# The final layernorm and residual of a transformer layer: the second half on VectorE, scale and shift read from PSUM

## What was changed

The loop over the two halves is written out. The statistics of the second half are computed on VectorE right after the broadcast of the first half, and before the first half's passes. The second half's scale and shift are broadcast into psA, which is free by then, and are read from there by VectorE with no copy to SBUF. All three passes of the second half are on VectorE, and only the third waits for the load of the residual.

```diff
-            out_store = {}
-            for nt in range(NT):
-                if nt == 1:
-                    p.wtd("y", out_store[0])
-                    xl = p.dma("y", "x2ld", lambda en, n_=nt: en.dma_start(
-                        out=x2s[:], in_=x2_scr[:, :, n_ * 512:(n_ + 1) * 512]))
-                else:
-                    xl = xl0
-                if nt == 0:
-                    p.wt("t", sV, vsave)
-                    vr = stats_math()
-                else:
-                    vr = stats_math(from_sb=st_ss2)
-                sr = bcast_rb(vr)
-                eng = "v" if nt == 0 else "g"
-                p.wt(eng, sS, sr)
-                p.wtd(eng, xl)
-                if nt == 1:
-                    p.wt("g", sV, prev_vout)
-                p.dat(eng, lambda en, n_=nt: en.tensor_tensor(
-                    tmpf[:], vd[:, :, n_ * 512:(n_ + 1) * 512], bcast_ap(rbc, DC, 512), ALU.mult))
-                p.dat(eng, lambda en: en.tensor_tensor(tmpf[:], tmpf[:], bcast_ap(bbc, DC, 512), ALU.add))
-                vout_ = p.dat(eng, lambda en: en.tensor_add(x2s[:], x2s[:], tmpf[:]))
-                p.wt("y", p.dsem[eng], vout_)
-                out_store[nt] = p.dma("y", "outst", lambda en, n_=nt: en.dma_start(
-                    out=out_h[:, :, n_ * 512:(n_ + 1) * 512], in_=x2s[:]))
-                prev_vout = vout_
+            p.wt("t", sV, vsave)
+            vr0 = stats_math()
+            sr0 = bcast_rb(vr0)
+            p.wt("v", sT, sT.n)
+            vr1 = stats_math(from_sb=st_ss2)
+            p.wt("t", sV, vr1)
+            p.dat("t", lambda en: en.matmul(psA[:, 0:512], ones_r[:], st_r[:], start=True, stop=True))
+            tA = p.dat("t", lambda en: en.matmul(psA[:, 512:1024], ones_r[:], st_b[:], start=True, stop=True))
+            p.wt("v", sS, sr0)
+            p.wtd("v", xl0)
+            p.dat("v", lambda en: en.tensor_tensor(
+                tmpf[:], vd[:, :, 0:512], bcast_ap(rbc, DC, 512), ALU.mult))
+            p.dat("v", lambda en: en.tensor_tensor(tmpf[:], tmpf[:], bcast_ap(bbc, DC, 512), ALU.add))
+            v0 = p.dat("v", lambda en: en.tensor_add(x2s[:], x2s[:], tmpf[:]))
+            p.wt("y", sV, v0)
+            out_store = {0: p.dma("y", "outst", lambda en: en.dma_start(
+                out=out_h[:, :, 0:512], in_=x2s[:]))}
+            p.wtd("y", out_store[0])
+            xl1 = p.dma("y", "x2ld", lambda en: en.dma_start(
+                out=x2s[:], in_=x2_scr[:, :, 512:1024]))
+            p.wt("v", sT, tA)
+            rA = bass.AP(psA, 0, [[1024, 128], [0, DC], [1, 512]])
+            bA = bass.AP(psA, 512, [[1024, 128], [0, DC], [1, 512]])
+            p.dat("v", lambda en: en.tensor_tensor(tmpf[:], vd[:, :, 512:1024], rA, ALU.mult))
+            p.dat("v", lambda en: en.tensor_tensor(tmpf[:], tmpf[:], bA, ALU.add))
+            p.wtd("v", xl1)
+            v1 = p.dat("v", lambda en: en.tensor_add(x2s[:], x2s[:], tmpf[:]))
+            p.wt("y", sV, v1)
+            out_store[1] = p.dma("y", "outst", lambda en: en.dma_start(
+                out=out_h[:, :, 512:1024], in_=x2s[:]))
```

## The computation

```python
x = x + _layernorm(attn(_layernorm(x), Wq, Wk, Wv, Wo))
x = x + _layernorm(ffn(_layernorm(x), gate_w, up_w, down_w, gate_s, up_s, down_s))
# ffn: out = (silu(x @ gate_w.T * gate_s) * (x @ up_w.T * up_s)) @ down_w.T * down_s
# _layernorm(v): (v - mean) / sqrt(var + 1e-5) over the last axis
# x is (2, 4096, 2048) float32, the inner width of the ffn is 5632
```

## Where the time went without the edit

| | |
|---|---|
| time, median of 2 runs | 4279.64 us (4226.39 to 4332.89) |
| profiled execution, its own time | 4226.78 us |
| its span, slowest core (core 1) | 4225.2 us |
| spans of the 8 cores | 4182.4 to 4225.2 us |
| mean granted TensorE clock, core 1 | 0.871 |
| PE busy | 3134.8 us (74%) |
| VectorE (DVE) busy | 1344.6 us (32%) |
| ScalarE (ACT) busy | 714.1 us (17%) |
| GpSimd (POOL) busy | 404.6 us (10%) |

### Profiler output for the unedited kernel

The page is one execution under the profiler, slowest core; times in us unless marked ns, Lnnn a source line. Parts: engine busy times, 40 slices in busy tenths (PEclk is TensorE's granted clock), DMA queues, the critical chain, the costliest instruction groups (busy, mean ns, idle before and its releaser), DMA issues.

```text
span 4225.2 us, 34411 instructions; the slowest of 8 cores (4182.4 to 4225.2 us)
## 1 busy us (share of the span) xinstructions
PE 3134.8 (74%) x12480; PEld 1161.7 (27%) x12480; DVE 1344.6 (32%) x1249; ACT 714.1 (17%) x720; POOL 404.6 (10%) x287
## 2 busy tenths in 40 slices
PE   5562678988888956888888887635888888688870
PEld 1110233433333422111111112202333333233320
DVE  3674614645545546222222221252000000000022
ACT  2221000000000000444444442110000000000000
POOL 0000000000000000333333331000000000000004
PEclk9775889999999978888888888867999999899985
DMA  5663921011111172011111103222333333333323
GB/s 165 192 180 100 153 55 59 35 58 54 55 59 54 42 122 72 18 40 40 40 40 40 40 11 81 39 105 55 60 60 62 60 66 63 84 55 57 60 35 119
DMA packets 183204, 294.30 MB, mean 70 GB/s; under 512 B 6656, under 2 KB 121344, under 8 KB 180864
## 3 DMA queue, kind: packets, MB, share of 16 engines
q0 software_dynamic: 44352, 102.77, 14.7%
q1 hardware_dynamic: 138688, 189.34, 14.4%
HBM read 323.54 MB, written 71.30 MB: 93 GB/s over the span
## 4 chain that ended last, share of the span: by engine, by line
PE 65%; DVE 13%; DMA 10%; ACT 5%; issue 3%; POOL 2%; another core or an unknown queue 1%; POOLq 0%; SPq 0%; ACTq 0%; DVEq 0%
PE psA L159 23%; PE psB L159 19%; PE psD L159 8%; PE psC L159 7%; PE psE L159 6%; DMA xa<-xctx 2%; ACT esb L547 2%; DMA lns<-ln_scr 2%; POOL esb L557 2%; DVE hdn L748 1%; DVE lno L273 1%; DVE lno L271 1%; ACT gt L745 1%; DMA lnq<-ln_scr 1%; DMA wos<-wo 1%
## 5 line engine op out<-in xcount | busy, mean ns | idle before, releaser
L159 PE MATMUL psA<-h,gsb 128*128 128x512 bf16 x1408 | 331.8, 396 | 158.0 <-DVE hdn L748 127.9
L159 PE MATMUL psA<-lns,wk_sb 128*128 128x512 bf16 x1024 | 243.6, 399 | 148.9 <-DMA lns<-ln_scr 90.5
L557 POOL TENSOR_TENSOR esb<-esb,mask_sb 128x1024 bf16<-128x1024 bf16 x128 | 271.0, 2117 | 803.7 <-ACT esb L547 803.7
L159 PE MATMUL psB<-h,usb 128*128 128x512 bf16 x1408 | 311.1, 379 | 0.0
L557 DVE TENSOR_TENSOR esb<-esb,mask_sb 128x1024 bf16<-128x1024 bf16 x128 | 104.9, 819 | 569.9 <-ACT esb L547 569.9
L748 DVE SCALAR_TENSOR_TENSOR hdn<-psB,us_sb,gt 128x1024 bf16<-128x1024 f32 x44 | 56.5, 1283 | 720.9 <-ACT gt L745 720.9
L159 PE MATMUL psD<-wv_sb,lns 128*128 128x512 bf16 x1024 | 235.6, 384 | 22.4 <-DMA wv_sb<-wv 22.4
L159 PE MATMUL psE<-esb,ones_c 128*1 128x512 bf16 x768 | 244.7, 402 | 0.0
L159 PE MATMUL psD<-esb,vsb 128*128 128x512 bf16 x512 | 160.6, 396 | 111.5 <-POOL esb L557 79.7
L159 PE MATMUL psC<-wv_sb,lns 128*128 128x512 bf16 x1024 | 235.2, 383 | 10.7 <-DMA wv_sb<-wv 10.7
L159 PEld LDWEIGHTS psA<-h,gsb 128*128 128x128 bf16 x1408 | 139.5, 101 | 351.3 <-issue 207.2
(11 more groups left out here) (153 smaller groups left out, 3130.0 us busy)
## 6 DMA issues: line engine op xcount, KB each, us to landing
xa<-xctx SPq DMA_DIRECT2D x8, 4096.0 KB, 27.6
gsb<-wg POOLq DMA_DIRECT2D x44, 512.0 KB, 5.2
usb<-wu POOLq DMA_DIRECT2D x44, 512.0 KB, 7.1
dsb<-wd POOLq DMA_DIRECT2D x32, 704.0 KB, 6.2
ln_scr<-lno SPq DMA_DIRECT2D x10, 2048.0 KB, 11.4
lns<-ln_scr SPq DMA_DIRECT2D x8, 2048.0 KB, 11.0
k_scr<-kout SPq DMA_DIRECT2D x128, 128.0 KB, 1.8
v_scr<-vout SPq DMA_DIRECT2D x32, 512.0 KB, 2.7
```

The lines of the kernel that those rows point to most:

```text
L159: en.matmul(o, l, r, start=a, stop=z))
L557: en.tensor_mul(b[:], b[:], m)))
```

## Forecast, written ahead of the run

The prediction took the serial chain after the last down-projection matmul as what the change shortens: 38.6 - 5.7 = 33 us less, final store landing at 4192 against 4225.2, plus a small offset, 4194 us; range 4165 to 4238 us.

## Timing with the edit

The edit saved 0.86% of the run time.

| | before | after |
|---|---|---|
| ratio of the times, after to before | | 0.9914, 95% interval 0.9883 to 0.9945 |
| profiled execution, its own time | 4226.78 us | 4183.96 us |
| span of the slowest core | 4225.2 us (core 1) | 4182.3 us (core 7) |
| spans of the 8 cores | 4182.4 to 4225.2 us | 4151.9 to 4182.3 us |
| mean granted clock, the 8 cores | 0.871 to 0.876 | 0.876 to 0.877 |

The kernel became 0.86% faster (0.55% to 1.17%), some 36 us of 4227 (23 to 49 us). In about half of all executions of either kernel the cores of one die run at a lower clock and the time is some per cent longer, so the plain medians (4375.8 us of 12 runs after, 4250.01 us of 10 before) say nothing of the change, and the ratio leaves those executions out.

A forecast was written before the change was run, and what follows sets the result against it.

The forecast's parts named there:

- 38.6 us gained behind the reload: Tail, after the x2s reload: 47.3 us of GpSimd passes becomes 8.7 us of VectorE, 38.6 us less.
- 5.7 us lost to the second half's statistics: Tail, before the first half's passes: statistics moved ahead hold VectorE to about 4116.4, adding 5.7 us to the chain.
- The two hidden passes: Tail, second half's first two VectorE passes: about 17.5 us, hidden under store and reload with some 10 us to spare.
- The transfers: Tail, first half's store and the reload of x2s: taken to last 27.3 us together.
- The way to a slower time: PE work, 65% of the chain: granted clock 0.85 instead of 0.871 adds some 68 us, about 4261 us.

## Review

### Why the prediction was right, and the two parts of the gain

**The main cause.** The kernel is 0.86% faster because its serial tail, counted from the first copy of the statistics after the last large matmul to the end, is 32 us shorter: 129.0 us before and 96.9 us after on the slowest cores, 128.0 and 95.5 us in the median of the eight. Before, three GpSimd passes of 15.75, 15.76 and 15.66 us stood behind the reload of the residual; after, one VectorE pass of 8.69 us does, and the two others run while the first half is stored and the residual reloaded. The prediction had 33 us: 38.6 us gained behind the reload (three GpSimd passes replaced by one VectorE pass) less 5.7 us lost to the second half's statistics, which now come first. Both terms were borne out, so it was right by its mechanism and not only by its number.

**It is two parts, and neither does it alone.** With only the engine changed, all three passes still behind the reload, the median tail was 107.2 us: 20.8 us less than before. With only the order changed, two GpSimd passes beside the transfers, it was 114.0 us: 14.0 us less. With both, and the statistics where they had been, it was 91.4 us: 36.6 us less. So the order is worth 14.0 us on GpSimd, where the three passes run on without a gap and end last. On VectorE the difference is 107.2 - 91.4 = 15.8 us, but the 91.4 us kernel also reads scale and shift from PSUM: VectorE waited 4.07 us for that broadcast, against 5.54 us for the first half's with its two ScalarE copies, and VectorE ends last there. Some 1.5 us of the 15.8 is therefore the missing copies and 14.3 us the order; this is an estimate, since no run changed the order alone on VectorE.

**The early statistics cost time, as predicted.** The prediction charged 5.7 us for computing the second half's scale and shift ahead of the first half's passes. In the profile after, the first pass starts 4105.73 - 4085.42 = 20.3 us into the tail, against 4110.73 - 4096.20 = 14.5 us before: 5.8 us. With the statistics put back behind those passes the slowest core's tail fell from 96.9 to 91.4 us, and the median by 4.1 us. The median fell by less than 5.8 us because VectorE then needs 28.8 us for statistics, broadcast and two passes, while store and reload take 27.0 us in the median (26.1 to 28.5 us). So this one part of the change is a loss: it takes the statistics out of a shadow that was only 1.8 us too short in the median core, and puts them on the path. The prediction named the cost, but did not say that the change would be faster without this part.

**The two hidden passes.** The prediction said that the 17.5 us of the second half's first two passes fit under store and reload with some 10 us to spare. On the slowest core VectorE idled 11.03 us before the third pass, with the reload as releaser. It allowed for a slower read from PSUM; there was none (8.69 us with the broadcast operand in PSUM and in SBUF alike).

**The transfers.** Store and reload were taken as 27.3 us, unchanged. From the store's issue to the first operation that waited for the reload they took 28.5 us on the slowest core after, against 27.6 us before; these 0.9 us are what the gain of 32.1 us lacks of the 33. They go with the core and not with the passes that now run beside the transfers: in the median core the pair took 26.7 us before, 27.1 us with three VectorE passes all behind the reload, and 27.0 us after. The median tail fell by 32.5 us.

**The time of the whole.** The forecast of 4194 us is 0.9922 of the 4226.78 us of the profiled execution before; the measured ratio is 0.9914 (0.9883 to 0.9945). The profiled execution after took 4183.96 us, 10 us less than forecast, and these 10 us come from ahead of the tail: the slowest core reached the tail at 4096.2 us before and at 4085.4 us after, in code that the change does not touch. With that code unchanged, the median core reached it at 4077.9 us before, 4066.0 us after, and 4078.1, 4066.6 and 4084.0 us in the three experiments, and within one execution the eight cores spread by 30 to 42 us there. So the nearness of 4194 to any one execution is in part luck, and this is why a range of 73 us was given for a change known to a few us. What moves the head was not tested.

**The clock.** The way to a slower time was priced at a granted clock of 0.85, about 4261 us. It did not come in the profiled executions: in all five the mean clock of a core was 0.871 to 0.878. Nor does the clock make the gain. From 0 to 4045 us it was 0.88 to 0.89 on every core, before and after; in the tail it was 0.50, the lower of TensorE's two levels (1.2 and 2.4 GHz), from 4100 to 4150 us on every core of both. A shorter tail therefore raises the mean by itself.

**What the pages say of the passes.** The Trainium skill, in "VectorE: DVE Perf Modes", section "The TRN2 errata", gives (N+151)/0.96 ns for an fp32 `tensor_tensor`, checked there at N = 512 and 2048. Worked out for N = 8192 that is an estimate of 8691 ns, and the traces show 8692 ns.

The Trainium skill, in "VectorE: DVE Perf Modes", section "The perf-mode tier table", gives `tensor_tensor` double rate for bf16 in SBUF and single rate for fp32 or with any PSUM operand. The trace agrees for the PSUM operand (8687 ns); for a bf16 with an fp32 operand in SBUF, which that table does not list, it shows the same rate (8693 ns).

The Trainium skill, in "GPSIMD Engine Reference", section "Elementwise — side-by-side cycle accounting", has GpSimd 1.96 times slower for an fp32 `tensor_tensor` add at N = 2048. Here, at N = 8192, it was 15.66 / 8.69 = 1.80 times for the fp32 pass and 15.76 / 8.69 = 1.81 times for the others.

### What to carry to other kernels

When one buffer must be stored and then reloaded, ask of each operation behind the reload whether it reads that buffer. Two of three here did not, and moving them ahead was worth 14 us with the passes on GpSimd and, by the estimate above, about as much on VectorE. Then ask which engine ends last once they have moved: with the order changed and the passes left on GpSimd, the tail stayed at 114.0 us, and only with both did it fall to 91.4 us.

Work that already stands in the shadow of a transfer is not to be moved ahead of the operation that starts the transfer. Doing so cost 4.1 us in the median core here and 5.5 us on the slowest, while VectorE idled 11 us in the shadow that it had left.

Where the heads of cores scatter by 30 us, judge a change of the tail by the tail, cut at one instruction that all versions share.

### What the runs showed that was not expected

The cost of a pass did not depend on where its broadcast operand lay. This view of the groups of the kernel after, from 4098 us to the end (busy us, mean ns of one, idle before), shows it:

```profile
L824 DVE TENSOR_TENSOR tmpf<-vd,rbc 128x8192 bf16<-128x8192 bf16 x1 | 8.7, 8693 | 0.1
L826 DVE TENSOR_TENSOR tmpf<-tmpf,bbc 128x8192 bf16<-128x8192 bf16 x1 | 8.7, 8693 | 0.1
...
L838 DVE TENSOR_TENSOR tmpf<-tmpf,psA 128x8192 bf16<-128x8192 bf16 x1 | 8.7, 8689 | 0.1
L837 DVE TENSOR_TENSOR tmpf<-vd,psA 128x8192 bf16<-128x8192 bf16 x1 | 8.7, 8687 | 0.1
```

So the two copies of scale and shift from PSUM to SBUF (0.59 us each) bought nothing for a pass of this size. Where a pass stands right behind its broadcast, they cost time: with the copies it waited 5.54 us, and with the operand read from PSUM 4.07 us. Nor did a VectorE or GpSimd pass slow down beside a transfer of x2s: 8.69 us and 15.75 us in either case. The time of store and reload together differed between cores of one execution by 2.4 us (26.1 to 28.5), more than anything else in the tail.
